# Second attention: full score steps, 40 per batch, with the causal mask added on PE

## What was changed

- A step of the first scores now fills both banks to 512 columns: five steps per group instead of six, so 40 per batch. Blocks 2 and 0 share a step. The mask is added by a product of a bf16 identity with the bf16 mask, broadcast over the diagonal blocks, into the same bank; DVE only takes maxima.
- The second scores are in five full steps too, with blocks 1 and 3 sharing one; Exp covers both banks whole. Steps are spread five to three slots, with a skew of 9 instead of 10, and the value products stand ahead of the second scores.
- Silu becomes Tanh on ACT and one more operation on DVE, with halved scales.
- The transposes of the next batch's tokens start a slot earlier and use four banks.
- At the start the tokens come in four transfers, and all constants but the identity come later.
- In the final stage two sums per tile move from DVE to PE, as products with the fp32 identity, and ACT applies the shifts and copies the result out.

```diff
-SINGLE = [[(q, n)] for n in range(2) for q in range(2)]
-DOUBLE = [HEADS1[:2], HEADS1[2:]]
-S1_BANKS = [(i, hs) for i, sets in ((0, DOUBLE), (1, DOUBLE), (2, SINGLE), (3, SINGLE)) for hs in sets]
-S2_BANKS = [(j, hs) for j, sets in ((0, SINGLE), (1, SINGLE), (2, DOUBLE), (3, DOUBLE)) for hs in sets]
-NS = len(S1_BANKS)
-NQUAD = NS // 2
+STEPS1 = [[(1, (0, 1), 0)]] + [[(2, (n,), 0), (0, (n,), 3 * P)] for n in range(2)] + [[(3, (n,), 0)] for n in range(2)]
+STEPS2 = [[(0, (n,), 0)] for n in range(2)] + [[(1, (n,), 0), (3, (n,), 3 * P)] for n in range(2)] + [[(2, (0, 1), 0)]]
+NQUAD = len(STEPS1)
+
+MASKS, MASK_AT = (0, 1, 3, 2), (1, 3, 3, 4)
...
-STEP0, PER_SLOT = 5, 2
-SKEW = 10
-NSTEP = KV1 * NQUAD + 16
+STEP0, SKEW = 5, 9
+NSTEP = KV1 * NQUAD + 13
 
 
 def steps_at(s):
-    lo = (s - STEP0) * PER_SLOT
-    return [i for i in range(lo, lo + PER_SLOT) if 0 <= i < NSTEP]
+
+    lo, hi = (max(0, (5 * (s_ - STEP0) + 2) // 3) for s_ in (s, s + 1))
+    return [i for i in range(lo, hi) if i < NSTEP]
...
-MEASURE_X, NORM_X, FRONT_X = 30, 36, 43
+MEASURE_X, NORM_X = 30, 36
+FRONT_X, HALVES_X, BANKS_X = (42, 43, 44, 45), (44, 44, 45, 46), ("T0", "T1", "P0", "P1")
...
+        def probs_of(j):
+
+            return {0: probs0, 1: probs13[:, :, 0:3 * P], 2: probs2, 3: probs13[:, :, 3 * P:4 * P]}[j]
...
-            tokens_in(0)
-            for dst, src in ((ident[:, :], identity), (mask[:, :], causal), (ident_b[:, :], identity_b),
-                             (rope1[:, :, :, :].rearrange("p a t d -> p (a t d)"), rope1_tables),
-                             (gate_bias[:, :], gate_b.partition_broadcast(P)), (dsc[:, :], down_scale.partition_broadcast(P)),
-                             (gsc[:, :], gate_scale), (usc[:, :], up_scale)):
-                sp.dma_start(dst, src).then_inc(const_in, 16)
-            for r in range(RAW):
+            for t in range(NT):
+                sp.dma_start(X[0][:, t, :], x[0, t * P:(t + 1) * P, :]).then_inc(*x0_in[t].hit(0))
+                if t == 0:
+                    sp.dma_start(ident[:, :], identity).then_inc(ident_in, 16)
+            for r in range(2):
...
+                        for dst, src in ((mask[:, :], causal), (ident_b[:, :], identity_b),
+                                         (rope1[:, :, :, :].rearrange("p a t d -> p (a t d)"), rope1_tables),
+                                         (gate_bias[:, :], gate_b.partition_broadcast(P)), (dsc[:, :], down_scale.partition_broadcast(P)),
+                                         (gsc[:, :], gate_scale), (usc[:, :], up_scale)):
+                            sp.dma_start(dst, src).then_inc(const_in, 16)
...
+                    dst = {0: probs0, 1: probs13, 2: probs2}[j]
+                    act.activation(dst[:, heads_of(ns), :].rearrange("p (b n) i -> p b n i", n=len(ns)),
+                                   psE[:, :, :].rearrange("p b (n i) -> p b n i", n=len(ns)), ACT.Exp).then_inc(*exp_done.hit(c, g, x_))
...
+                        act.activation(silu[:, m % 2, :], ps["P0"][:, :], ACT.Tanh, scale=ghalf[:, m:m + 1])\
+                            .then_inc(*tanh_done.hit(n, m))
...
-                act.activation(fin_h[:, k % 4, :], fin_place(k)[0], ACT.Copy, scale=pd_rstd[:, k:k + 1]).then_inc(*fin_h_done.hit(k))
+                act.activation(fin_h[:, k % 4, :], fin_place(k)[0], ACT.Identity, scale=pd_rstd[:, k:k + 1],
+                               bias=pd_shift[:, k:k + 1]).then_inc(*fin_h_done.hit(k))
...
+            def fin_copy(k):
+                act.wait_ge(*fin_back.need(k))
+                copy(fin_place(k)[1], ps[OUT_BANKS[k % 2]][:, :]).then_inc(*fin_out.hit(k))
...
-                    i_, nh, m = pair_heads(S1_BANKS, x_)
-                    w = (i_ + 1) * P
-                    src = psT[:, :, 0:nh * w].rearrange("p b (n s) -> p b n s", s=w)
-                    corner = src[:, :, :, i_ * P:w]
-                    dve.wait_ge(*score1.need(c, g, 2 * x_ + 1))
-                    dve.tensor_tensor(corner, corner, mask[:, :].unsqueeze(1).unsqueeze(1).to_broadcast([P, 2, nh, P]), ALU.add)\
-                        .then_inc(*corner_done.hit(c, g, x_))
-                    dve.wait_ge(*corner_done.need(c, g, x_))
-                    dve.reduce_max(row_max[:, g % 2, i_, m].rearrange("p (b n) -> p b n", n=nh), src, AX_X)\
-                        .then_inc(*max_done.hit(c, g, x_))
+                    dve.wait_ge(*score1.need(c, g, x_))
+                    for block, ns, at in STEPS1[x_]:
+                        w = (block + 1) * P
+                        last = dve.reduce_max(row_max[:, g % 2, block, heads_of(ns)].rearrange("p (b n) -> p b n", n=len(ns)),
+                                              psT[:, :, at:at + len(ns) * w].rearrange("p b (n s) -> p b n s", s=w), AX_X)
+                    last.then_inc(*max_done.hit(c, g, x_))
...
+                if i < 8 and i % 2 == 0:
+                    m = 4 * q + i // 2
+                    dve.wait_ge(*tanh_done.need(n, m))
+                    dve.scalar_tensor_tensor(silu[:, m % 2, :], silu[:, m % 2, :], 1.0, ps["P0"][:, :], ALU.add, ALU.mult)\
+                        .then_inc(*silu_done.hit(n, m))
...
-                    dve.scalar_tensor_tensor(z, fin_h[:, new % 4, :], pd_shift[:, new:new + 1], z, ALU.subtract, ALU.add)\
-                        .then_inc(*fin_sum.hit(new))
-                if 0 <= old < NF:
-                    n, (x3_, z) = 4 + old % 4, fin_place(old)
-                    dve.wait_ge(*fin_w.need(old))
-                    dve.wait_ge(*fin_shift2.need(old))
-                    dve.scalar_tensor_tensor(z, z, var_eps[:, n:n + 1], x3_, ALU.subtract, ALU.add).then_inc(*fin_out.hit(old))
-                if new < NF:
...
-                    dve.scalar_tensor_tensor(z, z, moments[:, n, 0:1], gam, ALU.subtract, ALU.mult).then_inc(*fin_scaled.hit(new))
+                    dve.wait_ge(*fin_moments[0].need(mid))
+                    dve.scalar_tensor_tensor(z, ps[SUM_BANKS[mid % 2]][:, :], moments[:, n, 0:1], gam, ALU.subtract, ALU.mult)\
+                        .then_inc(*fin_scaled.hit(mid))
...
+            def fill_both(banks, emptied):
+
+                if banks[0] in empties:
+                    pe.wait_ge(*empties[banks[0]])
+                    if empties[banks[1]] != empties[banks[0]]:
+                        pe.wait_ge(*empties[banks[1]])
+                empties[banks[0]] = empties[banks[1]] = emptied
+                return [ps[bank] for bank in banks]
...
+                dst = fill_both(TB, max_done.need(c, g, x_))
+                for part, (block, ns, at) in enumerate(STEPS1[x_]):
+                    w = (block + 1) * P
+                    for m, pair in enumerate(ns):
+                        for q in range(2):
+                            rows_ = slice(64 * q, 64 * q + 64)
+                            pe.matmul(dst[q][:, at + m * w:at + (m + 1) * w], QT[rows_, g % 3, pair, cols(block)],
+                                      KT[rows_, g % 3, 0:w], start=(part == 0 and m == 0), stop=False, skip_group_check=True)
+
+                nh, nc_ = len(STEPS1[x_][0][1]), len(STEPS1[x_])
+                for q in range(2):
+                    corner = dst[q].rearrange("p (n s) -> p n s", n=nh)[:, :, (4 // nh - nc_) * P:512 // nh]
+                    last = pe.matmul(corner.rearrange("p n (k s) -> p (n k) s", s=P) if nh == 1 else corner, ident_b[:, :],
+                                     mask[:, :].unsqueeze(1).to_broadcast([P, max(nh, nc_), P]), start=False, stop=True,
+                                     skip_group_check=True)
+                last.then_inc(*score1.hit(c, g, x_))
...
+                dst = fill_both(EB, exp_done.need(c, g, x_))
+                for j, ns, at in STEPS2[x_]:
+                    w, nh = S - j * P, len(ns)
+                    for q in range(2):
+
+                        rows_ = slice(64 * q, 64 * q + 64)
+                        last = pe.matmul(dst[q][:, at:at + nh * w].rearrange("p (h i) -> p h i", i=w), KT[rows_, g % 3, cols(j)],
+                                         QT[rows_, g % 3, ns[0]:ns[0] + nh, j * P:S], start=True, stop=True)
+                last.then_inc(*score2.hit(c, g, x_))
...
+                if i is not None and values_at(i):
+                    values(c, *values_at(i))
...
+            for k in range(NF + FIN_SKEW):
+                if k < NF:
+                    pe.wait_ge(*fin_h_done.need(k))
+                    pe.wait_ge(*fin_gated.need(k))
+                    dst = fill(SUM_BANKS[k % 2], fin_scaled.need(k))
+                    pe.matmul(dst[:, :], ident[:, :], fin_h[:, k % 4, :], start=True, stop=False)
+                    pe.matmul(dst[:, :], ident[:, :], fin_place(k)[1], start=False, stop=True).then_inc(*fin_sum.hit(k))
+                old = k - FIN_SKEW
+                if 0 <= old < NF:
+                    x3_, z = fin_place(old)
+                    pe.wait_ge(*fin_w.need(old))
+                    dst = fill(OUT_BANKS[old % 2], fin_out.need(old))
```

(2 more changed lines are left out.)

## What the kernel has to compute

```python
# x: (8, 512, 512); every product in fp32
x  = x + LN(attn0(LN(x)))        # linear attention, 16 heads of 128, 4 kv heads, decay by position
h  = silu(g) * u                 # feed-forward: g, u = LN(x) @ Wg.T, LN(x) @ Wu.T (integer weights, scaled)
x  = x + LN(h @ Wd.T)
# second attention: 32 heads of 16, 8 kv heads, 4 query heads to each
scores = einsum('bhtd,bhsd->bhts', q, k) / sqrt(16) + triu(-inf, k=1)
y  = softmax(scores) @ v
x  = x + LN(y @ wo.T)
# last: a gate per token, a small recurrent block on the last token of each batch,
# then two layer norms of LN(x) + sigmoid(gate) * row, one after the other, and the residual
```

## Baseline

| | |
|---|---|
| median of three runs | 4232.41 us (4232.01 to 4233.1) |
| profiled execution, its span | 4231.18 us, 4229.4 us |
| busy PE, DVE, ACT, POOL | 86%, 60%, 38%, 32% |
| mean granted clock of PE | 0.94 |
| PE's waits for row maxima, for exponentials, whole span | 107.5 us, 53.5 us |
| DVE's mask adds, its row maxima | 198.4 us in 384, 401.9 us in 384 |
| ACT's table loads before Silu and before Exp | 70 and 64, 1283 ns each |
| DVE's wait for the last constant at the start | 9.8 us |
| 720 to 800 us (steady attention): PE, DVE, ACT busy of 80; clock | 73.44, 54.16, 43.47; 0.98 |
| 3800 to 3880 us (attention alone): the same | 58.18, 51.57, 29.30; 0.65 |
| 4120 to 4160 us (final stage): PE, DVE, ACT, POOL busy of 40; clock | 0.00, 40.00, 11.34, 19.97; 0.50 |

### Its profile

One profiled execution on the slowest core, in us unless ns is written; L12 is line 12 of the kernel. 1 busy time (PEld: TensorE's weight loads), 2 busy tenths in 40 slices (PEclk: granted clock), 3 DMA queues, 4 the chain that ended last, 5 costly groups with the idle time before them and its releaser, 6 DMA issues.

```text
span 4229.4 us, 51038 instructions
## 1 busy us (share of the span) xinstructions
PE 3652.6 (86%) x18024; PEld 2669.3 (63%) x18024; DVE 2536.3 (60%) x4206; ACT 1602.0 (38%) x2364; POOL 1352.8 (32%) x1637
## 2 busy tenths in 40 slices
PE   6878899999999999999999999999999999967640
PEld 4756676577756776577757776677657775643310
DVE  5644567556664666556664666466755666465459
ACT  4422334524253434434353434433452425323112
POOL 2421442235312541245213531244223531211125
PEclk9989999999999999999999999999999999966765
DMA  6456433254324533353325442443325432231213
GB/s 232 169 193 244 159 134 141 77 203 152 127 91 149 176 116 131 122 181 130 143 79 183 140 164 71 174 140 135 140 77 198 155 120 91 99 104 70 110 40 119
DMA packets 173752, 578.98 MB, mean 137 GB/s; under 512 B 14679, under 2 KB 14935, under 8 KB 168126
## 3 DMA queue, kind: packets, MB, share of 16 engines
q1 hardware_dynamic: 169806, 568.37, 37.8%
q10 hardware_dynamic: 3696, 7.34, 0.5%
HBM read 490.19 MB, written 84.93 MB: 136 GB/s over the span
## 4 chain that ended last, share of the span: by engine, by line
PE 62%; DVE 20%; issue 6%; ACT 5%; POOL 4%; DMA 2%; SPq 0%; DVEq 0%; ACTq 0%; POOLq 0%
PE ps_P L1731 24%; PE ps_Y L1731 10%; PE ps_E L1731 6%; PE ps_O L1731 4%; PE ps_O L1917 4%; DVE row_max L1399 3%; PE ps_T L1883 3%; PE ps_T L1731 3%; POOL pT_lo L813 3%; DVE pf L1288 2%; PE ps_E L1901 2%; DVE ps_T L1396 2%; DVE stats L1195 1%; ACT pT_hi L943 1%; DVE stats L1658 1%
## 5 line engine op out<-in xcount | busy, mean ns | idle before, releaser
L1731 PE MATMUL ps_P<-XnT_hi,w_ring 128*128 128x512 f32 x3328 | 1086.2, 408 | 68.8 <-DVE XnT_lo L1171 14.5
L1731 PEld LDWEIGHTS ps_P<-XnT_hi,w_ring 128*128 128x128 f32 x3328 | 611.7, 192 | 255.2 <-issue 99.8
L1731 PE MATMUL ps_P<-XnT_lo,w_ring 128*128 128x512 f32 x1664 | 661.9, 398 | 0.0
L813 POOL TENSOR_TENSOR pT_lo<-pf,pT_hi 128x512 fp32r<-128x512 f32 x320 | 411.4, 1293 | 300.7 <-ACT pT_hi L943 296.1
L1057 ACT ACTIVATE probs<-ps_E 128x1024 f32<-128x1024 f32 (+2 forms) x384 | 339.1, 883 | 422.2 <-PE ps_E L1901 287.9
L831 POOL TENSOR_SCALAR_AFFINE_SELECT probs<-probs 128x512 f32<-128x512 f32 x256 | 163.2, 638 | 990.2 <-ACT probs L1057 989.9
L1399 DVE TENSOR_REDUCE row_max<-ps_T 128x2 fp32r<-128x768 f32 (+3 forms) x384 | 401.9, 1047 | 13.2
L885 POOL TENSOR_TENSOR hT_lo<-hf,hT_hi 128x512 fp32r<-128x512 f32 x128 | 164.6, 1286 | 645.3 <-ACT hT_hi L943 645.3
L1731 PEld LDWEIGHTS ps_P<-XnT_lo,w_ring 128*128 128x128 f32 x1664 | 318.9, 192 | 71.7
L1731 PE MATMUL ps_Y<-w_big,hT_hi 128*128 128x512 f32 x896 | 332.5, 417 | 26.4 <-DVE y_acc L1422 12.6
L804 POOL TENSOR_TENSOR sines<-swapped,sinT 128x512 f32<-128x512 f32 x160 | 214.3, 1340 | 380.2 <-ACT swapped L943 374.1
(11 more groups left out here) (285 smaller groups left out, 7099.4 us busy)
## 6 DMA issues: line engine op xcount, KB each, us to landing
w_ring<-split_dram SPq DMA_DIRECT2D x412, 512.0 KB, 3.4
w_big<-split_dram SPq DMA_DIRECT2D x64, 2048.0 KB, 7.7
dec<-decay SPq DMA_DIRECT2D x32, 1024.0 KB, 4.9
split_dram<-w_ring SPq DMA_DIRECT2D x58, 512.0 KB, 4.3
split_dram<-w_big SPq DMA_DIRECT2D x36, 512.0 KB, 4.3
wo1w<-split_dram SPq DMA_DIRECT2D x8, 2048.0 KB, 7.7
gatew<-split_dram SPq DMA_DIRECT2D x7, 2048.0 KB, 9.9
X<-x SPq DMA_DIRECT2D x8, 1024.0 KB, 10.6
```

Of the source, the lines that this page charges most:

```text
L813: pool.tensor_tensor(pT[1][:, k % 4, :], pf[:, k % 2, :], pT[0][:, k % 4, :].bitcast(F32), ALU.subtract).then_inc(*p_lo.hit(n, g, k))
L1731: last = pe.matmul(dst, stat[s_], mov[m_], start=first_ and k == 0, stop=last_ and k == n - 1)
```

## Timing with the edit

The edit saved 2.6% of the run time.

The changed kernel takes 4119.43 us (median of four runs, 4116.67 to 4121.42), beside 4232.21 us for the kernel before in the same runs: a ratio of 0.9742, 95% interval 0.9728 to 0.9757. The profiled execution took 4116.67 us.

What follows compares the result with a forecast made beforehand. The prediction took PE to bound the seven steady batches and DVE the final stage. It summed 14 + 15 + 10 + 10 + 26 = 75 us to reach 4157 us, between 4100 and 4240.

Steps and rivals of the forecast that it cites:

- Steady batches: Seven steady batches, bounded by PE: 14 us from mask products and fuller steps, 15 us from the next tokens' earlier transposes.
- a fuller step: First scores in steady batches: 40 fuller steps hand over two banks eight times less per batch.
- The mask on PE: Steady batches: 11 us of waits gone per batch against some 9 us of mask products with switching; net 2 us, 14 in all.
- The next tokens' transposes: Steady batches: earlier transposes of the next tokens give up to 2.2 us a batch, 15 us in all.
- Table loads: Tanh takes ACT's table loads off a path that rarely binds and shares DVE, which has room; no gain summed.
- The last attention alone: Last attention, without feed-forward beside it: it waits for DVE most and gains about 10 us.
- The final stage: Final stage, bound by DVE: two operations go to PE, which sets 3.75 us a tile; 32 tiles gain 26 us.
- The rival: Final stage: clock stays at 0.5, a tile takes 7.5 us, 94 us lost, ending near 4277 us; chance of slower 0.14.
- The start: Kernel start: DVE no longer waits for the last constant, a gain of about 10 us.

## Review

### Why the prediction was right, and where its sum was off

The kernel got 113 us faster, to 4119.43 us, where 75 us and 4157 us were forecast. The direction and the range held. The terms did not all hold, and in the steady batches the direction is partly luck: the exchange that the forecast named first there, mask products in place of DVE's adds, came to nothing, and the time came from a saving that its sum did not hold.

**The main cause is the full steps, with their schedule and the earlier place of the value products, not the move of the mask.** With six steps per group, two a slot, and the value products behind the feed-forward again, but with the mask still on PE, Tanh, the new start and the new final stage, the kernel took 4235.66 us, 1.0014 of the kernel before. With the mask back on DVE and all else changed it took 4122.76 us, not distinguishable from the changed kernel; with Silu back on ACT 4118.40 us. The earlier transposes, the start and the final stage stayed in every run and are read from the stages alone.

**Steady batches: 29 us forecast, 58 measured. This is the term that was mis-sized.** The forecast counted a fuller step only as fewer hand-overs of banks. It took PE's own time as unchanged but for the mask products. But a step of 1,024 score columns takes PE only a sixth more time than one of 512 (0.60 us against 0.52 from the first score to the next feed-forward product, each with 512 columns of mask). With five steps in place of six and the value products beside the second scores, PE is busy 241.7 us in a feed-forward stretch and not 250.1, for the same 1400 products, and waits 7 us less: 15.3 us a stretch, 100 us in the seven batches (3285.1 to 3185.1). Against this the other parts of the change cost 42 us there when the steps are left at six (3243.3 to 3285.1). With the mask on DVE and five steps the seven batches take 3186.2 us, 57 less than before. So what the steps are worth depends on where the mask is added; six steps with the mask on DVE and the rest changed were not run.

**The mask on PE: priced nearly right, and worth nothing.** The forecast was 11 us of waits gone for 9 us of products, a net of 2 us a batch; of the 9, 1.7 were put in for switching without a row behind them. The waits for maxima and exponentials did go (15.8 us to 1.4 a stretch with all parts of the change; 7.0 are left with six steps and the mask on PE, 10.4 with five and the mask on DVE). With five steps and the mask on DVE the wait for maxima is 8.0 us and PE is 10.0 us less busy, so the net was 0.3 us. With the mask left out of both engines the kernel took 4028.46 us, so the mask costs 91 us on PE, and about as much on DVE, as waits. On PE, 512 columns of mask cost about 0.5 us where they stand between first and second scores, 0.15 ahead of a feed-forward product, and 0.23 at the pace of the feed-forward's own products, which the forecast used.

**The next tokens' transposes: 2.2 us a batch forecast and taken, but given back.** PE's wait for the last low half of the next tokens is gone; a wait of 2.3 us for the gate's silu, which now passes through DVE, took its place. With Silu back on ACT this wait goes and PE waits 3.7 us for exponentials in place of 1.1, so the time stays.

**Table loads: rightly left out of the sum.** Silu's return brought 134 loads of 1283 ns, took DVE's operation on the gate away, and changed the time by 1 us, inside the interval. The Trainium skill, "ScalarE: Activation LUTs", § Table sets: the hidden batching unit, lists tanh in the set whose anchor is exp; the trace agrees, since the loads between them are gone in the changed kernel. The same page, § What ACT_TABLE_LOAD costs, gives 1283 ns for a load, which is this trace's mean. The page's rule to batch by set does not change this kernel's time: PE waits 3.7 us a stretch for exponentials with the loads and 1.1 without, and the operation on DVE that Tanh needs costs a wait of 2.3.

**The last attention alone: 10 us forecast, 31 measured.** PE waits for DVE most there, as said, but both parts of the change shorten it: 258.0 us before, 233.2 with full steps and the mask on DVE, 227.1 with the mask on PE. PE's wait for maxima went from 43.7 to 32.4 to 17.1 us. PE's granted clock rose with it, 0.67, 0.72 and 0.75, and no run tells what that gave.

**The final stage: 26 us forecast, 18 measured.** The rival, that PE's clock stays at 0.5 there and the stage loses 94 us, did not come: with PE busy for 124.5 of 137.7 us the granted clock was 0.96. PE sets the pace, as forecast, with DVE (109.3 us busy) close behind. The products were even cheaper than forecast: in the steady tiles they start 0.86 us apart and not 0.94, so a tile takes 3.43 us and 32 take 110. The sum took the pace for the whole stage; it left out PE's 13 us without work, half of them for ACT's copies of the result, the 7 us of products that spread the recurrent block's rows, and the first tiles, where the clock was 0.87. This term is the second that was mis-sized, the other way.

**The start: 10 us forecast, 8 measured.** The first rotary product starts 12.3 us earlier (at 28.5 us, 40.8 before). PE then waits 7.3 us for the value weights, which now come later, and 8.1 us are left at the end of the first batch.

### What to carry to other kernels

When PE bounds a stretch, price a small step that is put between other products by what its entry costs and not by its columns alone, and fill it to whole banks. Small steps side by side save an entry only when nothing of another kind stands between them: here first and second scores took about 0.7 us as a pair and 0.86 apart, but 1.19 as a pair with mask products between them, and 1.02 apart. Whether mask products placed elsewhere would keep the saving was not tried. Work that is moved from a waiting loop onto the bounding engine comes back as that engine's busy time; take both numbers from the rows before expecting a gain. Undo each part of a change alone: here undoing the part that names the change cost 3 us, inside the intervals, and undoing the rearrangement that came with it cost 116, the whole gain.

### What the runs showed that was not expected

A step of two or four products with 64 rows took 0.37 us with 512 columns or 768 and 0.43 with 1,024 in the kernel before, up to the next feed-forward product; with 512 columns of mask products behind it, 0.52 with 512 columns and 0.60 with 1,024. The Trainium skill, "TensorE: Matmul & The Clock Gate", § Back-to-back issue gap, lets the spacing of isolated products grow with their columns (134 cycles for 128, 518 for 512); the feed-forward's products come near to that (2.72 us for twelve of 512 in the kernel before), and these steps grow far less. What in the entry of a step costs the time, the other rows of the array, the change of weights or the change of bank, was not tried. One comparison points to the rows: the same step of 1,024 columns with 64 rows takes 0.34 us up to second scores, which use 64 rows too, and 0.43 up to a feed-forward product, which uses 128.
